# Queries and keys in float32, each head in 32 rows of the array, in place of six bands of bfloat16 parts

## The diff under test

Queries and keys stay in float32 from the projection on. A head takes 32 rows of the array: its 16 features lie in the even rows, the odd rows are zero beside the queries and one beside the keys, and the last row carries the negative maximum, which is now one float32 row a head and not three bfloat16 rows. A product for the maxima reads 31 rows, one for the scores 32, and heads 0 to 3 lie in rows 0, 32, 64 and 96 onwards. The maxima are taken in groups of two heads that write a bank each (before, a group was the two banks of one head), in an order in which successive groups change between heads 0, 1 and heads 2, 3; they are issued ahead of the scores of the same two heads. The splits into parts on VectorE, ScalarE and GpSimd go, and with them two thirds of the loads of queries and keys.

```diff
-                def store_parts(b, half, q, a, lo, parts, out):
+                def store_qk(b, half, q, a, read, qk, out):
 
                     c = 2 * b + half
-                    sp.wait_ge(lo, CT * c + q + 1)
+                    sp.wait_ge(read, CT * c + q + 1)
                     for gi in range(2):
                         unit = b * GROUPS + (a * UB + 2 * (q % 2) + gi)
-                        sp.dma_start(qk_d[unit, q // 2, :, :, half * CH:(half + 1) * CH].rearrange("s r t -> r s t"),
-                                     parts[q % 2][64 * gi:64 * gi + 64, :, :]).then_inc(out[q % 2], 16)
+                        sp.dma_start(qk_d[unit, q // 2, :, half * CH:(half + 1) * CH],
+                                     qk[q % 2][64 * gi:64 * gi + 64, :]).then_inc(out[q % 2], 16)
...
-                def low(c, q, mid, rest, parts, lo):
-                    pool.wait_ge(mid, CT * c + q + 1)
-                    nc.gpsimd.tensor_tensor(out=parts[q % 2][:, 2, :], in0=rest[q % 2][:, :],
-                                            in1=parts[q % 2][:, 1, :], op=ALU.subtract).then_inc(lo, 1)
...
-                def rest_of(c, q, bank, hi, lo, rest, parts, read):
-                    s = CT * c + q
-                    dve.wait_ge(hi, s + 1)
-                    at_least(dve, lo, s - 1)
-                    nc.vector.tensor_tensor(rest[q % 2][:, :], ps[:, bank, :], parts[q % 2][:, 0, :],
-                                            ALU.subtract).then_inc(read, 1)
...
-                def high(c, q, bank, done, out, parts, hi):
+                def take(c, q, bank, done, out, qk, read):
                     act.wait_ge(done, CT * c + q + 1)
                     at_least(act, out[q % 2], 32 * (2 * c + q // 2))
-                    nc.scalar.copy(parts[q % 2][:, 0, :], ps[:, bank, :]).then_inc(hi, 1)
-
-                def middle(c, q, read, rest, parts, mid):
-                    act.wait_ge(read, CT * c + q + 1)
-                    nc.scalar.copy(parts[q % 2][:, 1, :], rest[q % 2][:, :]).then_inc(mid, 1)
+                    nc.scalar.copy(qk[q % 2][:, :], ps[:, bank, :]).then_inc(read, 1)
...
-GPP = 2 * 4 + 1
-GPU = GH // 2 * GPP
+
+MAX_PIECES = [
+    ([(7, 0, 512, 0)], None),
+    ([(7, 512, 512, 0)], slice(3, 4)),
+    ([(6, 0, 512, 0)], None),
+    ([(6, 512, 384, 0), (0, 0, 128, 384)], slice(2, 4)),
+    ([(5, 0, 512, 0)], None),
+    ([(5, 512, 256, 0), (1, 0, 256, 256)], slice(1, 4, 2)),
+    ([(4, 0, 512, 0)], None),
+    ([(4, 512, 128, 0), (2, 0, 384, 128)], slice(0, 4, 3)),
+    ([(3, 0, 512, 0)], slice(3, 4)),
+]
+BLOCKS_OF = [(15, 16), (22, 24), (29, 32), (32, 36), (24, 29), (16, 22), (8, 15), (0, 8)]
+MAX_BANKS = len(MAX_PIECES)
+GPU = GH // 2 * MAX_BANKS
...
-        qs = [sb(f"qs{r}", [P, GH, T], BF16) for r in range(RING)]
-        ks = [sb(f"ks{r}", [P, GH, T], BF16) for r in range(RING)]
+        qs = [sb(f"qs{r}", [P, T]) for r in range(RING)]
+        ks = [sb(f"ks{r}", [P, T]) for r in range(RING)]
...
-                    for band in range(BANDS):
-                        at = slice(band, SROWS, BANDS)
-                        for which, part, dst in ((0, Q_PART[band], qs[r]), (1, K_PART[band], ks[r])):
-                            sp.dma_start(dst[at, :, :], qk_d[u, which, part, :, :].rearrange("(h f) t -> f h t", f=HD)
-                                         ).then_inc(qk_in[r], 16)
+                    if u < RING:
+                        sp.wait_ge(ones_ready, 2 * (u + 1))
+                    for which, dst in ((0, qs[r]), (1, ks[r])):
+                        sp.dma_start(dst[0::2, :], qk_d[u, which, :, :]).then_inc(qk_in[r], 16)
...
-                    for p in range(PARTS):
-                        sp.dma_start(qs[u % RING][SROWS + p:SROWS + p + 1, :, :]
-                                     .rearrange("o h (t q) -> o (h t) q", q=P),
-                                     mrows[p * GH * TT:(p + 1) * GH * TT, :]).then_inc(rows_in, 16)
+                    for h in range(GH):
+                        at = GROW * (h + 1) - 1
+                        sp.dma_start(qs[u % RING][at:at + 1, :].rearrange("o (t q) -> o t q", q=P),
+                                     mrows[TT * h:TT * (h + 1), :]).then_inc(rows_in, 16)
...
-                def maxima(group, bank):
+                def maxima(group):
+
                     u, g = divmod(group, GPU)
-                    r, (m, k) = u % RING, divmod(g, GPP)
-                    out = sm[:, 2 * (group % 2) + bank, :]
-                    if g == 0 and bank == 0:
-                        pe.wait_ge(qk_in[r], 16 * 2 * BANDS * (u // RING + 1))
-                    if bank == 0 and group >= 2:
+                    r, m, k = u % RING, g % 2, g // 2
+                    pieces, diagonal = MAX_PIECES[k]
+                    if g == 0:
+                        pe.wait_ge(qk_in[r], 16 * 2 * (u // RING + 1))
+                    if group >= 2:
                         pe.wait_ge(sm_read, group - 1)
-
-                    def dots(h, t, first, n, col, start):
-                        return nc.tensor.matmul(out[:, col:col + n], qs[r][0:SROWS, h, t * P:(t + 1) * P],
-                                                ks[r][0:SROWS, h, first:first + n], start=start, stop=True,
-                                                skip_group_check=True)
-
-                    blocks = out.rearrange("p (a c) -> p a c", c=P)
-                    if k == GPP - 1:
-                        dots(2 * m + bank, 3, 0, 512, 0, True)
-                        diagonal = blocks[:, 3:4, :]
-                    else:
-                        h, t = 2 * m + k // 4, 7 - k % 4
-                        if bank == 0:
-                            dots(h, t, 0, 512, 0, True)
-                            return
-                        n = (t + 1) * P - 512
-                        dots(h, t, 512, n, 0, True)
-                        if t < 7:
-                            dots(h, 6 - t, 0, 512 - n, n, False)
-                        diagonal = blocks[:, t - 4::7 - t, :] if t < 7 else blocks[:, 3:4, :]
-                    last = nc.tensor.matmul(diagonal, neg_ident[:, :], mask[:, 0:diagonal.shape[1], :],
-                                            start=False, stop=True, skip_group_check=True)
-                    if bank:
-                        last.then_inc(sm_ready, 1)
+                    banks = [sm[:, 2 * (group % 2) + n, :] for n in range(2)]
+                    for n, out in enumerate(banks):
+                        h = 2 * m + n
+                        rows = slice(GROW * h, GROW * (h + 1) - 1)
+                        for t, first, w, col in pieces:
+                            last = nc.tensor.matmul(out[:, col:col + w], qs[r][rows, t * P:(t + 1) * P],
+                                                    ks[r][rows, first:first + w], start=(col == 0), stop=True,
+                                                    skip_group_check=True)
+                    if diagonal is not None:
+                        for out in banks:
+                            at = out.rearrange("p (a c) -> p a c", c=P)[:, diagonal, :]
+                            last = nc.tensor.matmul(at, neg_ident[:, :], mask[:, 0:at.shape[1], :],
+                                                    start=False, stop=True, skip_group_check=True)
+                    last.then_inc(sm_ready, 1)
 
                 def row(u):
                     uses = row_uses(u)
                     if uses >= BANKS:
                         pe.wait_ge(st_read, uses - BANKS + 1)
-                    pe.wait_ge(mparts_ready, u + 1)
-                    nc.tensor.matmul(st[0:PARTS * GH * TT, uses % BANKS, 0:P],
-                                     mparts[:, :, :, :].rearrange("p s h t -> p (s h t)"),
-                                     neg_ident[:, :], start=True, stop=True).then_inc(st_ready, 1)
+                    pe.wait_ge(top_ready, u + 1)
+                    nc.tensor.matmul(st[0:GH * TT, uses % BANKS, 0:P], top[:, :, :].rearrange("p h t -> p (h t)"),
+                                     neg_ident_f[:, :], start=True, stop=True).then_inc(st_ready, 1)
 
                 def scores(u, s, h):
                     uses, r = score_uses(u, s, h), u % RING
                     if s == 0 and h == 0:
-                        if u == 0:
-                            pe.wait_ge(ones_ready, RING)
-                        pe.wait_ge(rows_in, 16 * PARTS * (u + 1))
+                        pe.wait_ge(rows_in, 16 * GH * (u + 1))
                     if uses >= BANKS:
                         pe.wait_ge(st_read, uses - BANKS + 1)
+                    rows = slice(GROW * h, GROW * (h + 1))
                     for j, half, col, w in PIECES[s]:
-                        last = nc.tensor.matmul(st[:, uses % BANKS, col:col + w],
-                                                ks[r][0:MASK_TERM, h, j * P:(j + 1) * P],
-                                                qs[r][0:MASK_TERM, h, 512 * (half + 1) - w:512 * (half + 1)],
```

(74 more changed lines are left out.)

## The computation

```python
xn = layernorm(x)
s = attn(xn)            # rotated with the model's width, 16 heads of 16, causal softmax, output projection
g = silu(ffn(xn))       # rmsnorm, rotated per head, 16 heads of 16, causal softmax; then 8 experts, top 2, capacity
out = x + s * g
# in both attentions, for each sequence and head:
scores = einsum('bhqd,bhkd->bhqk', q, k) / sqrt(16)
scores = where(causal, scores, -inf)
y = einsum('bhqk,bhkd->bhqd', softmax(scores), v)
```

## The kernel as it stood

| | before |
|---|---|
| time, median of 3 runs | 2888.88 us |
| the profiled execution's own time, its span | 2909.78 us, 2908.0 us |
| TensorE busy | 2510.8 us (86%) |
| VectorE busy | 1931.5 us (66%) |
| ScalarE busy | 1617.5 us (56%) |
| GpSimd busy | 1085.5 us (37%) |
| moved by DMA | 380.69 MB |

### Its profile

One profiled execution on the slowest core, in us unless ns is written; L12 is line 12 of the kernel. 1 busy time (PEld: TensorE's weight loads), 2 busy tenths in 40 slices (PEclk: granted clock), 3 DMA queues, 4 the chain that ended last, 5 costly groups with the idle time before them and its releaser, 6 DMA issues. The chain is left out here.

```text
span 2908.0 us, 44313 instructions
## 1 busy us (share of the span) xinstructions
PE 2510.8 (86%) x16093; PEld 1219.3 (42%) x16095; DVE 1931.5 (66%) x2833; ACT 1617.5 (56%) x3264; POOL 1085.5 (37%) x1255
## 2 busy tenths in 40 slices
PE   5999994999999999999999998888787759776946
PEld 3555552344444444444444443333332325443335
DVE  5889885877777777787777778777674534333413
ACT  2555552466677677767677765555554535443721
POOL 3555544122223222332222232111247846674223
PEclk9999996799999999999999999898888879897978
DMA  5888887333444545445444443223325533553259
GB/s 154 226 244 236 233 219 199 74 95 87 140 120 131 154 119 152 114 120 154 122 138 131 125 138 93 82 74 83 66 63 78 81 70 82 115 108 69 49 175 321
DMA packets 424266, 380.69 MB, mean 131 GB/s; under 512 B 99664, under 2 KB 352752, under 8 KB 424048
## 3 DMA queue, kind: packets, MB, share of 16 engines
q1 hardware_dynamic: 371296, 354.50, 44.9%
q0 software_dynamic: 52752, 23.36, 4.2%
HBM read 218.64 MB, written 140.34 MB: 123 GB/s over the span
## 5 line engine op out<-in xcount | busy, mean ns | idle before, releaser
L1224 DVE TENSOR_REDUCE b_block_max<-b_sm 128x8 f32<-128x1024 f32 x1152 | 1353.2, 1218 | 686.6 <-PE b_sm L939 684.0
L1189 ACT ACTIVATE b_probs<-b_st 128x512 f32<-128x512 f32 x2304 | 1255.9, 605 | 724.1 <-PE b_st L962 700.1
L921 PE MATMUL b_sm<-b_ks,b_qs 96*128 96x512 bf16 (+3 forms) x3072 | 734.7, 340 | 132.4 <-DVE b_block_max L1224 106.4
L962 PE MATMUL b_st<-b_qs,b_ks 99*128 99x512 bf16 (+3 forms) x3072 | 785.6, 334 | 35.5 <-DMA b_qs<-b_mrows 28.7
L1436 POOL TENSOR_SCALAR_AFFINE_SELECT b_probs<-b_probs 128x1024 f32<-128x1024 f32 (+1 forms) x320 | 296.0, 929 | 1086.3 <-ACT b_probs L1189 1085.8
L979 PE MATMUL b_acc<-b_probs,b_vv 128*32 128x512 f32 (+3 forms) x6144 | 594.7, 522 | 22.5 <-POOL b_probs L1436 22.3
L921 PEld LDWEIGHTS b_sm<-b_ks,b_qs 96*128 96x128 bf16 x3072 | 282.5, 100 | 489.0 <-DVE b_block_max L1224 199.0
L962 PEld LDWEIGHTS b_st<-b_qs,b_ks 99*128 99x128 bf16 x3072 | 277.9, 99 | 380.7 <-issue 189.7
L939 PE MATMUL b_sm<-b_mask,b_neg_ident 128*128 128x256 bf16 (+1 forms) x1280 | 334.3, 261 | 0.0
L979 PEld LDWEIGHTS b_acc<-b_probs,b_vv 128*32 128x32 f32 x6144 | 175.0, 115 | 296.7 <-issue 218.4
L939 PEld LDWEIGHTS b_sm<-b_mask,b_neg_ident 128*128 128x128 bf16 x1280 | 128.5, 100 | 58.2 <-issue 8.8
(11 more groups left out here) (168 smaller groups left out, 2095.2 us busy)
## 6 DMA issues: line engine op xcount, KB each, us to landing
b_qs<-qk_scratch SPq DMA_DIRECT2D x384, 128.0 KB
b_ks<-qk_scratch SPq DMA_DIRECT2D x384, 128.0 KB
v_scratch<-a_vst SPq DMA_DIRECT2D x128, 256.0 KB, 3.7
b_vv<-v_scratch SPq DMA_DIRECT2D x64, 512.0 KB, 4.5
qk_scratch<-a_main_parts SPq DMA_DIRECT2D x128, 192.0 KB, 3.1
qk_scratch<-a_turned_parts SPq DMA_DIRECT2D x128, 192.0 KB, 3.4
b_pair_y<-b_yo SPq DMA_DIRECT2D x256, 64.0 KB
b_pair_den<-den_scratch SPq DMA_DIRECT2D x256, 64.0 KB
```

What stands on the lines that cost most here:

```text
L921: return nc.tensor.matmul(out[:, col:col + n], qs[r][0:SROWS, h, t * P:(t + 1) * P], ks[r][0:SROWS, h, first:first + n], start=start, stop ...
L962: last = nc.tensor.matmul(st[:, uses % BANKS, col:col + w], ks[r][0:MASK_TERM, h, j * P:(j + 1) * P], qs[r][0:MASK_TERM, h, 512 * (half + ...
L1189: nc.scalar.activation(probs[n % PBUFS][:, h, :], st[:, uses % BANKS, :], ACT.Exp).then_inc(st_read, 1)
L1224: nc.vector.tensor_reduce(to, of, AX.X, ALU.max).then_inc(sm_read, 1)
```

## A guess before measuring

The prediction took TensorE to bound the attention stage: 64 units at 7 us more add 450 us, removed splits and loads return about 40 us, giving 3300 us, range 2870 to 3640 (slower 0.75, same 0.05, faster 0.2).

## On the chip

Run time went up by 23.8%.

The changed kernel takes 3580.19 us (median of 4 runs, 3576.64 to 3589.42) against 2886.97 us for the kernel before (4 runs): a ratio of 1.2385, 95% interval 1.2354 to 1.2417, 693 us slower. TensorE is now busy 3414.4 of 3580.5 us (95%), and DMA moves 296.96 MB where it moved 380.69 MB.

A forecast was written before the change was run, and what follows sets the result against it.

The forecast's parts named there:

- TensorE sets the pace in the attention stage: Attention, 1000 to 1400 us: TensorE busy 383 of 400 us, VectorE 300, ScalarE 284; a four-head unit takes 30.6 us.
- the array can at best do as well as before: Query-key dots: about 15 us a unit before; in float32 18 us with all four row groups always busy.
- half of the overlap: Scores and maxima in attention: half the full overlap expected, 7 us more a unit, 64 x 7 = 450 us.
- three score banks and the mask products: Attention: these banks and 128-row products between pairs stand against scores running beside the other two heads' maxima; no separate size.
- full overlap: Attention dots: all four row groups stay busy, dots cost what they did, removed waits leave 2860 us; faster 0.2.
- running side by side is what pays back the passes: Attention dots: row groups side by side repay part of float32's passes; sharing rows costs some 9 us a unit, about 4150 us.
- the spare time of the late units: Attention around 2000 us: TensorE busy only 299 of 400 us, so extra work there is partly hidden.
- about 40 us return by what is removed: Removed splits and two thirds of query and key loads: about 40 us back, mainly from 22 us key wait and row waits.

## Afterwards

### Why the prediction was right, and which term was too small

**The main cause.** The change made the dots of queries and keys four times as long on the rows that they hold, and won back only part of that by running heads side by side on different rows. With queries and keys in one bfloat16 part (which leaves out their lower digits), and the new layout, order and waits kept, the kernel takes 2916.48 us in place of 3580.19: 664 of the 693 us are the price of float32 in this order of work. Between 1000 and 1400 us TensorE is busy 400 of 400 us in the changed kernel (383 before), and a unit of four heads takes 42.5 us (30.6 before). Its clock is not the cause: over the run 0.956 was granted, and 0.930 before.

**That TensorE sets the pace in the attention stage, and that the array can at best do as well as before: right.** The prediction took the price of a float32 product from the values, 1.03 us for four heads side by side, against some 0.41 us for a pair in bfloat16. The dots gave this price: four products of 512 columns ran in 1.11 us where scores of two heads met the maxima of the other two, and a pair alone took 0.96 us. The range, 2870 to 3640 us, held the result, 3580, near its upper end.

**That half of the overlap would be had, 7 us more a unit: the term that was too small.** It measured 11.9 us a unit between 1000 and 1400 us, and 10.5 on the mean of all 64 units, and the predicted 3300 us were 280 short. The prediction named three score banks and the mask products as what stands against the overlap. Two things did, and only the first of them was among those named:
- The second score of a pair waits for one of three banks of PSUM, which the score products write in turn, until ScalarE has read it, 93 times and 29.2 us in 400 us; two scores of 512 columns then take 1.75 us in place of 0.96. With the exponential taken of only 64 of 512 columns, so that the bank comes free sooner, the kernel took 3427.33 us, 153 less.
- The values, and the product for the router, stand between the scores of heads 0 and 1 and the maxima of heads 2 and 3, which are meant to run together. With the maxima issued ahead of the values, and nothing else moved, the kernel took 3244.2 us, 336 less. The kernel and the diff show this order; the prediction did not weigh it.

Together the two edits gave 3055.66 us, 525 us less, so three quarters of the excess went with overlap that was not had: 336 us by the order alone, the rest only in a kernel that leaves out most of the exponentials. The prediction's full overlap, "dots cost what they did", was not reached even so: 159 us over the 2896.92 us of the kernel before remain, and TensorE is still busy 399 of 400 us. Whether the mask products, which take the whole array, the remaining waits or the rows that stay empty make these up was not tried.

The Trainium skill (TensorEngine Tiling (Array Packing), PSUM Bottleneck) says that tiling speeds up TensorE but not the emptying of PSUM, which may then become the bottleneck. The trace agrees in part: TensorE waits for banks, the 29.2 us above, but with 400 of 400 us busy it stays the engine that sets the pace.

**That running side by side is what pays back the passes: right.** With the two heads of a pair put in the same rows, so that they follow each other, the kernel took 7075.83 us, and a unit 99.5 us (193 maxima at 48 a unit between 3000 and 3400 us). A large part of that is the clock, 0.60 on the mean where the changed kernel had 1.00: without it a unit would take 99.5 x 0.60 = 60 us, an estimate, still 17 more than the 42.5 of the changed kernel. No term of the sum had a clock in it.

**That the spare time of the late units hides part: right.** From first score to first score, units 9 to 40 took 13.4 us more each (30.3 to 43.7), units 41 to 64 only 6.9 more (43.0 to 49.9), so some 24 x 6.5 = 156 us were hidden there, an estimate. TensorE's 299 busy us of 400 around 2000 us became 396. The prediction put nearly all of its 7 us a unit on the path; part of the larger price was not.

**That about 40 us return by what is removed: not seen in the end.** The attention starts 24 us earlier (474.60 in place of 498.72 us), 11 of them by a shorter wait for keys, but its first score starts at 537.73 us where it started at 536.59, because the maxima ahead of it take longer. TensorE's waits for the rows of the maxima fell from 28.7 to 0.8 us over the run; it is busy in that time now, so what they returned can't be told apart. The projection stays bound by TensorE: busy 300 of 300 us between 100 and 400 us (296 before), though VectorE fell from 267 to 187 us there. So taking work and 84 MB of transfers off engines that do not set the pace returned almost nothing that can be seen.

### What to carry to other kernels

In these runs a product of 512 columns in float32 on a quarter of the array's rows held them about as long as one on all rows (some 0.85 us; 120.3 us / 128 = 0.94 us in the projection), four times one in bfloat16 (0.20 us). So such a layout could at best come near breaking even here, and only while all four row groups have work: four float32 products side by side took 1.11 us, four in bfloat16 one after the other 4 x 0.20 us. Go through the issue order and look at what stands between the products that are meant to run together, at every step and not only at the one that repeats most, and count how many result banks must be free at once for it. Moving one group of products ahead of another was worth 336 us here. To split a loss, undo the data type alone and the order alone: the sums (664 of 693; 336 and 153 of 525) then show which part is the price and which is lost overlap.

### What the runs showed of the hardware that was not expected

TensorE's granted clock fell while it was busy without a pause. With the heads of a pair in the same rows, so that its dots stood on one or two of the four row groups at a time, the engine was busy 200 of 200 us between 700 and 900 us at a mean clock of 0.60; the changed kernel, with dots on up to four row groups, was as busy in the same stretch at 1.00:

```profile
700.00:900.00 200.00, 200.00 (x1537) 94.03 (x1535) 109.60 (x130) 103.36 (x201) 30.11 (x39) 1.00 0.21 59
```

Finer windows show both levels: with the pair in the same rows the clock was 1.00 (2.4 GHz) from 3190 to 3200 us and 0.50 (1.2 GHz) from 3204 to 3230 us, TensorE busy throughout, and the values, which were the same in both kernels, took 3.58 us in place of 1.86. The changed kernel ran so too at the start of its attention: 20 of 20 us busy from 480 to 500 us, with only maxima, at 0.50, and 20 of 20 us from 560 to 580 us, with scores beside them, at 1.00. The Trainium skill (TensorE: Matmul & The Clock Gate, What's actually happening) says of the clock that "the default state is throttled, and activity releases the throttle." The busy share of the profile does not show the difference here: it is 100% in all of these stretches. What holds the clock down in them was not tried apart. With queries and keys in one bfloat16 part, so with less work for the array and pauses between, the clock was 0.853 over the run; a set of values took 1.20 us there and 1.09 in the changed kernel.
